# A small vision tower on eight cores: gate work moved behind the experts, products ordered by tile shape

**Trace summary.** One profiled execution on the slowest core, in us unless ns is written; L12 is line 12 of the kernel. 1 busy time (PEld: TensorE's weight loads), 2 busy tenths in 40 slices (PEclk: granted clock), 3 DMA queues, 4 the chain that ended last, 5 costly groups with the idle time before them and its releaser, 6 DMA issues.

```text
span 76.3 us, 1430 instructions; the slowest of 8 cores (75.9 to 76.3 us)
## 1 busy us (share of the span) xinstructions
PE 69.4 (91%) x540; PEld 51.8 (68%) x540; DVE 39.2 (51%) x146; ACT 28.3 (37%) x65; POOL 12.5 (16%) x34
## 2 busy tenths in 40 slices
PE   3989989999898999999996899998979999999970
PEld 3845757798567879797875645686458943887740
DVE  1032120998909758594982689853953740440230
ACT  1602224333345065010265727776146894200000
POOL 6519068700050230000000000000600000000000
DMA  0998899999999979997999961000000000002001
GB/s 0 230 147 222 273 289 341 288 284 227 275 251 225 209 170 242 225 215 152 273 442 386 350 262 41 0 0 0 9 0 0 0 0 0 0 0 58 2 0 61
DMA packets 3772, 11.73 MB, mean 154 GB/s; under 512 B 669, under 2 KB 2709, under 8 KB 3541
## 3 DMA queue, kind: packets, MB, share of 16 engines
q1 hardware_dynamic: 3478, 11.53, 56.7%
q10 hardware_dynamic: 288, 0.12, 0.8%
HBM read 11.44 MB, written 0.22 MB: 153 GB/s over the span
## 4 chain that ended last, share of the span: by engine, by line
PE 69%; DVE 9%; DMA 9%; ACT 5%; issue 2%; SPq 2%; DVEq 0%
PE PSUM L385 62%; DMA W1K<-w1k 9%; PE PSUM L586 2%; PE PSUM L601 2%; DVE ST L963 2%; ACT L787 2%; DVE BD L1027 2%; PE PSUM L687 2%; SPq L356 1%; SPq L355 1%; DVE SD L865 1%; DVE H L1055 1%; ACT X2T L845 1%; ACT KT L795 1%; DVE MV L967 1%
## 5 line engine op out<-in xcount | busy, mean ns | idle before, releaser
L385 PE MATMUL PSUM<-WARM 128*128 128x256 f32 x38 | 11.3, 443 | 1.2 <-DVE WARM L860 1.2
L385 PEld LDWEIGHTS PSUM<-WARM 128*128 128x128 f32 x38 | 8.3, 226 | 3.5 <-DVE WARM L860 1.2
L385 PE MATMUL PSUM<-LINED,DG 128*128 128x144 f32 (+2 forms) x60 | 9.1, 303 | 0.3 <-DVE LINED L937 0.3
L385 PEld LDWEIGHTS PSUM<-LINED,DG 128*128 128x128 f32 x60 | 8.4, 189 | 0.9 <-issue 0.9
L385 PE MATMUL PSUM<-X,WE 128*128 128x196 f32 (+1 forms) x48 | 6.9, 335 | 0.0
L1157 POOL TENSOR_SCALAR_AFFINE_SELECT DG<-V 128x1024 f32<-128x1024 f32 x4 | 4.4, 1092 | 14.8 <-DVE TL L905 5.6
L385 PEld LDWEIGHTS PSUM<-X,WE 128*128 128x128 f32 (+1 forms) x48 | 5.6, 163 | 1.3 <-issue 0.8
L1202 POOL TENSOR_TENSOR H2B<-H,BC 128x192 f32<-128x192 f32 x2 | 1.2, 586 | 26.8 <-DVE H L1055 26.8
L865 DVE TENSOR_TENSOR SD<-W1K 128x192 f32<-128x192 f32 x6 | 1.9, 354 | 7.0 <-DMA W1K<-w1k 7.0
L877 DVE SCALAR_TENSOR_TENSOR OLG<-LINED,V,OLG 128x196 f32<-128x196 f32 (+2 forms) x8 | 3.2, 405 | 3.5 <-ACT LINED L737 3.5
L385 PE MATMUL PSUM<-X2T,MW 96*128 96x180 f32 x24 | 4.2, 321 | 0.5 <-ACT X2T L845 0.5
(11 more groups left out here) (159 smaller groups left out, 113.7 us busy)
## 6 DMA issues: line engine op xcount, KB each, us to landing
A<-a SPq DMA_DIRECT2D x2, 2880.0 KB, 33.5
MW<-mw SPq DMA_DIRECT2D x2, 576.0 KB, 19.8
PW<-pww SPq DMA_DIRECT2D x2, 448.0 KB, 9.2
X<-x SPq DMA_DIRECT2D x3, 196.0 KB, 5.4
W1K<-w1k SPq DMA_DIRECT2D x3, 192.0 KB, 5.4
WE<-plw SPq DMA_DIRECT2D x3, 192.0 KB, 7.6
BC<-bcw SPq DMA_DIRECT2D x1, 384.0 KB, 11.0
WQK<-wqk SPq DMA_DIRECT2D x1, 288.0 KB, 11.9
```

The source lines that it names most:

```text
L385: return nc.tensor.matmul(out, lhsT, rhs, start=start, stop=stop)
```

**Starting point.**

- measured time, median of 3: 78.02 us (77.92 to 78.33)
- the profiled execution's own time: 78.12 us
- its span, slowest core: 76.3 us (all cores 75.9 to 76.3)
- TensorE products busy: 69.4 us, 91%
- TensorE weight loads busy: 51.8 us, 68%
- VectorE busy: 39.2 us, 51%
- ScalarE busy: 28.3 us, 37%
- GpSimd busy: 12.5 us, 16%
- chain that ended last: TensorE, VectorE, DMA, ScalarE: 69%, 9%, 9%, 5%

**Task.**

```python
# tokens: two patch branches ("loc": 16x16 convolution, "g": Haar packet and 1x1), then
loc = dwconv(gelu(conv(x, pl_w) + pl_b), ...)         # depthwise 3x3, then 1x1
g = gelu(dwconv(gelu(conv(wavelet_packet(x), w1)), ...)); glob = conv(g, w2)
h = (1 - gate) * loc + gate * glob                    # gate from tanh(alpha)
h = relu(dwconv(h, f1)); h = relu(dwconv(h, f2)); h = dwconv(loc + h, f3)
t = layernorm(h) * ln_g + ln_b                        # 49 tokens and 2 class tokens, width 192
h = t + attention(layernorm(t))                       # 12 heads, values are the keys
x = layernorm(h)
patch_out = gelu(x[:, 6:] @ moe0_W1 + moe0_b1) @ moe0_W2 + moe0_b2
for i in range(6):                                    # 6 class rows, each with 2 of 5 experts' paths
    tok = x[:, i]
    eouts = [gelu(tok @ A1_W[a] + A1_b[a]) @ A2_W[c] + A2_b[c] for a, c in PAIRS[i]]
    p = softmax(tok @ G_W[i]); p = p * (p > min(p))   # the larger of two is kept
    cls_out[i] = sum(eouts * p / max(sum(p), 1e-6))
out = h + concat(cls_out, patch_out)
```

**Change tried.** The gate's products follow the up products. Its exponential on ScalarE follows the experts' gelus, and its arithmetic on VectorE follows the first output rows. The third expert hidden product precedes the first transposes of hidden rows. Key transposes go by width, loc's P products before its A product, w2's P product before its A products, with the readers in the same order. The bias product of f2 and f3 reads 128 rows (the first column of the identity, so that one row counts) in place of a one-row tile of ones, and the class products have 96 columns in place of 32, so that the class rows lie on partitions 64 to 87.

```diff
+        FIRST_ROW = CST[:, 0:1].to_broadcast([128, 128])
...
             def loc_from_a():
                 wa, _ = weights("loc")
-                mm(in_halves(PSUM[:, LOC_BANKS[0], 0:CA]), wa[:, 0:DA], padded(TL[:, :]), False, True).then_inc(loc_done, 1)
                 for j in range(2):
                     last = mm(PSUM[DB * j:DB * (j + 1), LOC_BANKS[1], 0:CP], wa[:, DA:D], half_of(TL[:, :], j), False, True)
                 last.then_inc(loc_done, 1)
+                mm(in_halves(PSUM[:, LOC_BANKS[0], 0:CA]), wa[:, 0:DA], padded(TL[:, :]), False, True).then_inc(loc_done, 1)
...
             pe.wait_ge(g2_ready, 2)
+            p_from_p("w2", W2_BANKS, G2P[:, :], False).then_inc(w2_done, 1)
             a_from_p("w2", W2_BANKS, G2P[:, :], False).then_inc(w2_done, 1)
-            p_from_p("w2", W2_BANKS, G2P[:, :], False).then_inc(w2_done, 1)
...
-                    mm(t3[l - 1], ONES[0:1, :], BF3[0:1, :], True, False)
+                    mm(t3[l - 1], FIRST_ROW, BF3, True, False)
...
             def transpose_keys(n):
-                for i in range(NP):
-                    for k, parts in enumerate((DA, DB)):
+                for k, parts in enumerate((DA, DB)):
+                    for i in range(NP):
...
-            out_cls_rows = PSUM[0:CT, CLS_BANK, 0:D]
+            def class_product(column, rhs, start, stop):
+
+                return mm(PSUM[0:3 * CT, CLS_BANK, 0:D], CST[:, column - 2 * CT:column + CT], rhs, start, stop)
+
             for u in range(NU):
                 pe.wait_ge(h2_ready, u + 1)
-                mm(out_cls_rows, CST[:, C_CLS + u * CT:C_CLS + (u + 1) * CT], H2[:, tile_rows(u)], u == 0, False)
+                class_product(C_CLS + u * CT, H2[:, tile_rows(u)], u == 0, False)
...
                 if c % 2 == 1:
                     last.then_inc(up_done, 1)
-                if c == 0:
-                    pe.wait_ge(ld_exp, 32)
-                    pe.wait_ge(tok_ready, NU)
-                    for q in range(NQ):
-                        for k in range(2):
-                            last = mm(PSUM[CT * q:CT * (q + 1), GATE_BANK, 0:2 * NCLS], TOK[0:HD, k * CT:(k + 1) * CT],
-                                      GW[:, k * 2 * NCLS:(k + 1) * 2 * NCLS], k == 0, k == 1)
-                    last.then_inc(gate_done, 1)
+
+            pe.wait_ge(ld_exp, 32)
+            pe.wait_ge(tok_ready, NU)
+            for q in range(NQ):
+                for k in range(2):
+                    last = mm(PSUM[CT * q:CT * (q + 1), GATE_BANK, 0:2 * NCLS], TOK[0:HD, k * CT:(k + 1) * CT],
+                              GW[:, k * 2 * NCLS:(k + 1) * 2 * NCLS], k == 0, k == 1)
+            last.then_inc(gate_done, 1)
...
             expert_hidden(1, [(a, HH, HH) for a in range(NQ)])
+            pe.wait_ge(hid_ready, 4)
+            expert_hidden(2, [(NQ, HQ * q, HQ) for q in range(NQ)])
             pe.wait_ge(hid_ready, HC)
             transpose_hidden(0, CPH * [128])
-            expert_hidden(2, [(NQ, HQ * q, HQ) for q in range(NQ)])
             transpose_hidden(1, CPH * [128])
...
             pe.wait_ge(eu_ready, 1)
-            mm(out_cls_rows, CST[:, C_SUM:C_SUM + CT], EU[:, :], False, True).then_inc(sum_done, 1)
+            class_product(C_SUM, EU[:, :], False, True).then_inc(sum_done, 1)
...
         # ScalarE
-            act.wait_ge(gate_diff, 1)
-            nc.scalar.activation(gexp, gdiff, ACT.Exp).then_inc(gate_exp, 1)
             for c in range(HC):
...
                 nc.scalar.activation(HE[:, n * HH:n * HH + width], PSUM[:, E1_BANK[n], 0:width], ACT.Gelu).then_inc(he_ready, 1)
+            act.wait_ge(gate_diff, 1)
+            nc.scalar.activation(gexp, gdiff, ACT.Exp).then_inc(gate_exp, 1)
...
         # VectorE: behind gdiff now come the copies of the hidden rows and main_rows(0), and then
+            dve.wait_ge(gate_exp, 1)
             link(nc.vector.tensor_reduce(gsum, gexp, AXX, ALU.add))
...
```

More of the change, by code:

```diff
@@ L110, in vit_tower @@
         WARM = sb("WARM", 256)
-        ONES = sb("ONES", 128)
         LINED = sb("LINED", 6 * 2 * (CP + LINE))
@@ L146, in vit_tower @@
         HX = sb("HX", NEXP * HC * CT)[:, :].rearrange("p (c t) -> p c t", t=CT)
-        GB, EU, YC = sb("GB", D), sb("EU", D), sb("YC", D, NCT)
+        GB, EU, YC = sb("GB", D), sb("EU", D), sb("YC", D)
         ST, MV, RS = sb("ST", 3 * NU * 6), sb("MV", 3 * NU * 2), sb("RS", 3 * NU)
@@ L376, in _ @@
             sp.wait_ge(yc_ready, 1)
-            sp.dma_start(out_cls, YC[:, :]).then_inc(cls_stored, 16)
+            sp.dma_start(out_cls, YC[2 * CT:2 * CT + NCT, :]).then_inc(cls_stored, 16)
             sp.wait_ge(main_stored, 16 * NU)
@@ L511, in _ @@
             pe.wait_ge(g2_ready, 2)
+            p_from_p("w2", W2_BANKS, G2P[:, :], False).then_inc(w2_done, 1)
             a_from_p("w2", W2_BANKS, G2P[:, :], False).then_inc(w2_done, 1)
-            p_from_p("w2", W2_BANKS, G2P[:, :], False).then_inc(w2_done, 1)
             t3 = [PSUM[:, T3_BANK[u], 0:D] for u in range(NU)]
             pe.wait_ge(ld_bc, 16)
+            pe.wait_ge(ld_cst, 16)
             pe.wait_ge(pads, 1)
@@ L755, in _ @@
             act.wait_ge(gate_step, 7)
-            for j, (dst, n) in enumerate(((LMA, CA), (LMP, CP))):
-                act.wait_ge(loc_done, j + 1)
+            for n_done, (j, dst, n) in enumerate(((1, LMP, CP), (0, LMA, CA))):
+                act.wait_ge(loc_done, n_done + 1)
                 nc.scalar.activation(dst[:, :], PSUM[:, LOC_BANKS[j], 0:n], ACT.Identity, bias=TH[:, 8 + j:9 + j],
@@ L936, in _ @@
             dve.wait_ge(lm_ready, 1)
+            nc.vector.scalar_tensor_tensor(out=CURP[0][:, :], in0=PSUM[:, W2_BANKS[1], 0:CP], scalar=TH[:, 3:4], in1=LMP[:, :],
+                                           op0=ALU.mult, op1=ALU.add).then_inc(curp_ready[0], 1)
+            dve.wait_ge(w2_done, 2)
+            dve.wait_ge(lm_ready, 2)
             nc.vector.scalar_tensor_tensor(out=padded(CURA[0][:, :]), in0=two_banks(W2_BANKS[0]), scalar=TH[:, 2:3], in1=in_halves(LMA[:, :]),
                                            op0=ALU.mult, op1=ALU.add).then_inc(cura_ready[0], 1)
[L939 to L942, removed]
             dve.wait_ge(pads, 1)
@@ L1099, in _, with main_rows @@
             nc.vector.tensor_scalar(gdiff, gown, gmax, None, ALU.subtract).then_inc(gate_diff, 1)
+            for n in range(2):
+                dve.wait_ge(hx_done, n + 1)
+                for d in range(2):
+                    last = nc.vector.tensor_copy(*from_first(n, d))
+                last.then_inc(hx_first, 1)
+                nc.vector.tensor_copy(*from_expert3(n)).then_inc(hx_second, 1)
+            def main_rows(u):
+                dve.wait_ge(down_done, u + 1)
+                dve.wait_ge(h2b_ready, u + 1)
+                nc.vector.tensor_tensor(Y[:, tile_rows(u)], PSUM[:, DOWN_BANK[u], 0:D], H2B[:, tile_rows(u)], ALU.add).then_inc(y_ready, 1)
+            dve.wait_ge(hx_done, 3)
+            for piece in range(3):
+                last = nc.vector.tensor_copy(*from_expert4(piece))
+            last.then_inc(hx_second, 1)
+            main_rows(0)
             dve.wait_ge(gate_exp, 1)
@@ L1115, in _ @@
             nc.vector.tensor_scalar(GB[:, :], B2R[:, :], gshare, None, ALU.mult).then_inc(gate, 1)
-            for n in range(2):
-                dve.wait_ge(hx_done, n + 1)
-                for d in range(2):
-                    last = nc.vector.tensor_copy(*from_first(n, d))
-                last.then_inc(hx_first, 1)
-                nc.vector.tensor_copy(*from_expert3(n)).then_inc(hx_second, 1)
-            def main_rows(u):
-                dve.wait_ge(down_done, u + 1)
-                dve.wait_ge(h2b_ready, u + 1)
-                nc.vector.tensor_tensor(Y[:, tile_rows(u)], PSUM[:, DOWN_BANK[u], 0:D], H2B[:, tile_rows(u)], ALU.add).then_inc(y_ready, 1)
-            dve.wait_ge(hx_done, 3)
-            for piece in range(3):
-                last = nc.vector.tensor_copy(*from_expert4(piece))
-            last.then_inc(hx_second, 1)
-            main_rows(0)
             dve.wait_ge(gate, links[0] + 3)
@@ L1140, in _ @@
             dve.wait_ge(sum_done, 1)
-            nc.vector.tensor_copy(YC[:, :], PSUM[0:NCT, CLS_BANK, 0:D]).then_inc(yc_ready, 1)
+            nc.vector.tensor_copy(YC[2 * CT:2 * CT + NCT, :], PSUM[2 * CT:2 * CT + NCT, CLS_BANK, 0:D]).then_inc(yc_ready, 1)
         @block.gpsimd
@@ L1162, in _ @@
             gp.memset(KV[:, :, :, :], 0.0).then_inc(kv_ones, 1)
-            gp.memset(ONES[:, :], 1.0)
             gp.memset(P[:, :, :, S:ROWS], 0.0)
```

**Outcome.** Faster: a run takes 1.2% less time than it did.

The changed kernel takes 77.2 us (median of 5 runs, 76.88 to 77.78) against 78.16 us (also of 5 runs, 77.92 to 78.33): a ratio of 0.988, 95% interval 0.985 to 0.992. The profiled execution took 77.14 us.

What follows compares the result with a forecast made beforehand. TensorE, busy 91% of the span, was taken as the limit, losing time at tile-shape changes. Keys 0.24, biases 0.24, gate 0.24, third expert 0.27 and last class product 0.12 made 1.1 us, giving 77.0 us, range 76.6 to 77.6.

Steps and rivals of the forecast that it cites:

- key transposes grouped by width, half of 0.48 counted: Key transposes: four changes of tile shape go, 0.48 us; half counted, 0.24, as ScalarE's copies and exponentials are nearly as late.
- two bias products on 128 rows: Bias products of f2 and f3: 0.59 us each with a one-row tile, 0.37 otherwise; 0.12 counted each, 0.24 together.
- gate's products behind the up products: Last stage: the gate's products move next to the experts', which have their column width; two changes go, 0.24 us.
- third expert product ahead of the transposes: Last stage: the third expert product moves ahead of the transposes; two changes of tile shape go, 0.27 us.
- last class product with 96 columns: End of the kernel: the last class product gets a 96-column tile, gaining 0.12 us.
- w2 and loc in a new order: Reordered w2 products gain VectorE time but delay the A half by a P product; net zero.
- the gate arithmetic: VectorE, last stage: 2.4 us of work moves behind the first output add, about 68.4 to 70.8, hidden before the sum product.
- The feared case: Last stage: gate arithmetic starts 2 to 3 us later than thought and delays the sum product, giving 78.6 us.
- the price of a change: TensorE: one change of tile shape costs about 0.15 us at the hidden transposes, 0.12 at the key transposes.

**Why the prediction was right, and which of its terms missed.**

The forecast was 77.0 us (76.6 to 77.6), and 77.2 us was measured. The main cause is the one it gave: TensorE is the limit, and it loses time each time the tile shape of its products changes, that is the rows and columns of its array that a product uses. With the gate's products put back between the up products of the last stage, which brings two changes back, the time from the first up to the first expert product grew from 3.98 to 4.29 us on all cores; with a second interruption it was 4.70. Moving the softmax alone, in the old kernel, left the time from the first up to the last class product at 16.14 us, within 0.01 us of before. With the one-row bias tile, the old place of the third expert product and the 32-column class products put back together, while ScalarE kept its new order, 0.27, 0.29 and 0.09 us came back, each in its own stretch.

The Trainium skill says it in "TensorEngine Tiling (Array Packing)", Key Properties: a change of tiling mode, and not of the tile alone, drains the engine. The traces agree: a change cost 0.14 to 0.16 us here, while the gate's products on 96x32 tiles and the experts' on 97x32 tiles follow each other without a gap (the first of the experts' records starts 0.15 us after the first of the gate's sixteen). Not every difference in columns costs: a hidden transpose on 64 columns amid products on 128 took 0.11 us, as one on 128 does, and which differences count is not settled here.

Term by term, in us:

| step of the prediction | foreseen | measured |
|---|---|---|
| key transposes grouped by width, half of 0.48 counted | 0.24 | 0.18 to 0.19 (0.58 on TensorE, 0.39 to 0.40 given back) |
| two bias products on 128 rows | 0.24 | 0.27 |
| gate's products behind the up products | 0.24 | 0.32 |
| third expert product ahead of the transposes | 0.27 | 0.29 |
| last class product with 96 columns | 0.12 | 0.09, then 0.14 lost behind it |
| w2 and loc in a new order | 0 | 0.09 |
| first two class products | not counted | 0.03 |

- Right: that only part of the gain at the keys would last. Before, each group of four key transposes took 0.92 us; grouped by width the two groups free TensorE 0.58 us sooner, and then ScalarE's copies of the values (46.93 to 48.22) and its exponentials (48.25) end last. With the old order of keys put back alone, the time up to the last class product grew by 0.19 us.
- Right: the gate arithmetic, now behind the first output add, is hidden. It was forecast for 68.4 to 70.8 us and ran from 67.69 to 70.05, and VectorE then idled 0.50 us for TensorE's products. The feared case, in which the arithmetic starts late and delays the sum product, did not come: the exponential was done at 66.30, 1.4 us before VectorE asked for it. Late was safe; early is not: with the exponential put back ahead of the gelus, the weights of the third expert product waited 1.93 us for ScalarE, and the kernel took 80.21 us.
- Missed in size: the price of a change. The forecast had 0.12 at the key transposes, from 0.48 us over four changes, and the same at the gate; it measured 0.58 / 4 = 0.145 at the keys, 0.32 / 2 = 0.16 at the gate and 0.29 / 2 = 0.145 at the experts. It had allowed 0.11 us for each transpose itself. That was too much: the grouped four start 0.63 us ahead of the next products (44.89 to 45.52) with two changes, which at 0.145 leaves about 0.085 for each, an estimate.
- Missed: that the new order of loc and w2 nets zero. The A half did start no sooner (2.93 us from G2A's product to the depthwise products in both). But before, the first products on P had to wait for VectorE:

```profile
25.81 0.69 PEld L385 LDWEIGHTS PSUM<-TAPP,PW 64*128 64x128 f32 x6 [0.24 <-DVE TAPP L916]
```

  and after, they do not:

```profile
25.97 0.69 PEld L385 LDWEIGHTS PSUM<-TAPP,PW 64*128 64x128 f32 x6
```

  VectorE now makes the input of the P half (CURP) ahead of that of the A half and ends its taps sooner, so from the depthwise products of A to these it is 2.34 us and not 2.43. This is read from the traces; no run put this order back alone.
- Missed: the end. The last class product starts 0.09 us sooner against the down products, but VectorE copies its result only after the second output add, which ended at 72.98; the copy began at 73.01, and so only 0.06 us sooner against the down products. From the store of the class rows to the end it is 0.09 us more, 2.00 against 1.91. So the term is slightly below nil: from the last down products to the end of the span it is 5.03 us against 4.98. All five kernels that ran with the class rows on partitions 64 to 87 took 1.98 to 2.02 us from this store to the end, the three with partitions 0 to 23 took 1.91; why stays open.

The sum up to the last class product is 1.28 us, less 0.14 in the tail: 1.14 us, against the 1.1 foreseen. That it comes so close is in part luck, for the misses offset each other: 0.25 us more than foreseen at the gate, the biases, the experts, the w2 order and the first class products, and 0.22 less at the keys and the end. The median spans of the dies fell by 1.2 to 1.3 us in the profiled executions, the measured median by 0.96 us. What makes up the difference seems to lie ahead of the change: in the profiled execution of the changed kernel the slowest core reached its first G2A product at 20.70 us, 0.6 us later than the median core, and in the one before at 20.45, 0.15 later. That this accounts for the timed runs also is argued from the profiles, not shown.

**What to carry to other kernels.**

Where TensorE is the limit, list its products in order with their tile shapes and count the changes: each cost about 0.15 us here, whether the products between them were small or not, and reordering independent products or padding a narrow or one-row tile to its neighbours' shape removed them without more work. Then ask what follows: 0.58 us won at one place became 0.19, as ScalarE was close behind, and the wider last product won nothing by the end of the kernel. Moving producers of a small side chain later on TensorE asks for the same move on the engines that consume it, or they block what stands behind them.

**What the runs showed of the hardware.**

- A one-row tile was no cheaper than a full one: the bias product has a record of 0.59 us with 1 row and with 128, and the 128-row one let the next weights in 0.12 to 0.18 us sooner.
- Two products between others of the same number of rows did not interrupt them: two hidden transposes in the midst of the down products took 0.22 us, 0.11 each, although one of them uses 64 columns and the products around it 128.
- A group of very short products that stood between products of another shape took about the same time at either size: 16 records of 12 columns held TensorE 0.26 us, 8 held it 0.24 us. Beside products of its own column width the 16 held it 0.15 us.
- With the gate's exponential put back ahead of the gelus, TensorE's products stood idle for 1.23 to 1.24 us in the last stage on all eight cores. One of them in the profiled execution then ran at a granted clock of 0.50 (1.2 GHz) from 66 to 68 us, and its six down records took 2.12 us against 1.14 on the others; the other seven kept 2.4 GHz. That took the slowest core from 17.15 to 18.81 us in the stage, and so the kernel's time. In the three other executions of that kernel two, six and three cores show a mean clock of 0.978, as this core does; in all executions of the changed kernel no core is below 0.997.
- The table load of ScalarE took 1.28 us in every run. The Trainium skill, "ScalarE activation tables: per-element evaluation and per-set limits", What a function is on this engine, gives 1283 ns between functions of different sets, and the traces agree.
